# A 512-step RK4 recurrence: blocks of 16 steps against one loop of single steps, sums folded, and chains cut in two

### Which function is being tuned?

```python
def _derivative(q, p, drive, coupling, bias):
    i_couple = jnp.tanh(q) @ coupling.T
    dq = q - q ** 3 / 3.0 - p + drive + i_couple + bias
    dp = EPSILON * (q + ALPHA - BETA * p)
    return (dq, dp)

# one step: drive is x[:, t, :]
dq1, dp1 = _derivative(q, p, drive, coupling, bias)
dq2, dp2 = _derivative(q + 0.5 * DT * dq1, p + 0.5 * DT * dp1, drive, coupling, bias)
dq3, dp3 = _derivative(q + 0.5 * DT * dq2, p + 0.5 * DT * dp2, drive, coupling, bias)
dq4, dp4 = _derivative(q + DT * dq3, p + DT * dp3, drive, coupling, bias)
q_next = clip(q + DT / 6.0 * (dq1 + 2 * dq2 + 2 * dq3 + dq4), -CLAMP, CLAMP)
p_next = clip(p + DT / 6.0 * (dp1 + 2 * dp2 + 2 * dp3 + dp4), -CLAMP, CLAMP)
# out[:, t, :] = x[:, t, :] + q_next; the start is q = p = cond
```

### What does the change do?

The blocks are gone. TensorE, ScalarE and VectorE each run one loop over 512 single steps. x, the start values, the coupling matrix and the bias now come to the kernel laid out as the chip holds them (the arrangement is made on the host), and the result leaves so too; the identity, all transposes of x, of the result and of the matrix, and ScalarE's copies of drive and trace are out. GpSimd works in rounds of 8 steps: it adds bias to x (`forced`), subtracts p (`force`), forms q1 - q0, q2 - q0, m2 + m3 and `last_force`, and adds x to the result. VectorE no longer makes `less_p`, `known` and `dq`: the base of a stage is made from `cubic` and a prepared `ends`, and the last stage's from differences of the q of the stages. Each turn, part sum, sum and tanh of a half is made in two instructions, of two chunks each, and TensorE waits for each of the two before the matmuls that use it. VectorE's loop now ends before `make_rest(1, 0)` where it ended after `make_last(1, 0)`. The core of the diff:

```diff
+            with eng.Fori(0, T) as t:
+                step = eng.snap(t + 1)
+                first, second = eng.snap(t * 2 + 1), eng.snap(t * 2 + 2)
+                for s in range(STAGES):
+
+                    eng.wait_ge(lanes_turned[0][s], second)
+                    eng.wait_ge(act_ready[0][s], first)
+                    for k in range(PIECE):
+                        to_low(s, k)
+                    eng.wait_ge(act_ready[0][s], second)
+                    for k in range(PIECE, PER):
+                        to_low(s, k)
+
+                    eng.wait_ge(lanes_turned[1][s], second)
+                    eng.wait_ge(parts_ready[0][s], step)
+                    for k, w in LOW_TO_HIGH[:BEFORE]:
+                        to_high(s, k, w)
+                    eng.wait_ge(act_ready[1][s], first)
+                    for k in range(PER, PER + PIECE):
+                        to_low(s, k)
+                    eng.wait_ge(act_ready[1][s], second)
+                    for k in range(PER + PIECE, CH):
+                        mm = to_low(s, k)
+                    mm.then_inc(lanes_ready[0][s], 1)
+                    for k, w in LOW_TO_HIGH[BEFORE:]:
+                        to_high(s, k, w)
+                    eng.wait_ge(parts_ready[1][s], step)
+                    for k in range(PER, CH):
+                        for w in range(PARTS):
+                            mm = to_high(s, k, w)
+                    mm.then_inc(lanes_ready[1][s], 1)
...
+            with eng.Fori(0, T) as t:
+                step = eng.snap(t + 1)
+                clips = eng.snap(step + 1)
+                counts = eng.snap(t * 2 + 1), eng.snap(t * 2 + 2)
+                for s in range(STAGES):
+                    after = (s + 1) % STAGES
+                    made = U if s == 3 else Q[s + 1]
+                    for g in range(G):
+                        for i in range(2):
+
+                            eng.wait_ge(q_ready[g][s], counts[i])
+                            eng.activation(of_piece(act_words[after % 2], g, i)[:, :, 0, :], of_piece(made, g, i),
+                                           ACT.Tanh).then_inc(act_ready[g][after], 1)
+                    if s == 3:
+                        eng.wait_ge(q_clipped, clips)
+                    eng.activation(square[after][:, :, :], Q[after][:, :, :], ACT.Square)\
+                       .then_inc(square_ready[after], 1)
...
+            def make_forced(t):
+                eng.tensor_tensor(forced[:, :, :], x_in[:, t, :, :], bias_wide[:, :, :], ALU.add)\
+                   .then_inc(forced_ready, 1)
+
+            def make_force(step):
+                eng.wait_ge(forced_ready, step)
+                eng.wait_ge(p0_ready, step)
+                eng.tensor_tensor(force[:, :, :], forced[:, :, :], p0[:, :, :], ALU.subtract)\
+                   .then_inc(force_ready, 1)
+
+            def add_x(t):
+                eng.tensor_tensor(x_out[:, t, :, :], Q[0][:, :, :], x_in[:, t, :, :], ALU.add)\
+                   .then_inc(out_made, 1)
...
+                for t in range(ROUND):
+                    step = count(r * ROUND + (t + 1))
+
+                    both = count((r * ROUND + (t + 1)) * 2)
+                    for g in range(G):
+                        eng.wait_ge(q_ready[g][0], both)
+                    eng.tensor_tensor(gain_one[:, :, :], Q[1][:, :, :], Q[0][:, :, :], ALU.subtract)\
+                       .then_inc(gain_one_ready, 1)
+
+                    for g in range(G):
+                        eng.wait_ge(q_ready[g][1], both)
+                    eng.tensor_tensor(gain_two[:, :, :], Q[2][:, :, :], Q[0][:, :, :], ALU.subtract)\
+                       .then_inc(gain_two_ready, 1)
+                    eng.wait_ge(m3_ready, step)
+                    eng.tensor_tensor(m_mid[:, :, :], m2[:, :, :], m3[:, :, :], ALU.add).then_inc(m_mid_ready, 1)
+                    eng.wait_ge(p4_ready, step)
+                    eng.tensor_tensor(last_force[:, :, :], forced[:, :, :], p4[:, :, :], ALU.subtract)\
+                       .then_inc(last_force_ready, 1)
+                    next_step = count(r * ROUND + (t + 2))
+                    if not (last and t == ROUND - 1):
+                        after = (t + 1) % ROUND
+                        if after % SOME == 0:
+                            eng.wait_ge(x_loaded[after // SOME], count(r * 16 + (16 if after else 32)))
+                        eng.wait_ge(last_force_ready, step)
+                        make_forced(after)
+                        make_force(next_step)
+                    if t % SOME == 0:
+
+                        eng.wait_ge(stored[t // SOME], count(r * 16 + 16))
+                    eng.wait_ge(q_clipped, next_step)
+                    add_x(t)
+
+            with eng.Fori(0, ROUNDS - 1) as r:
+                take_round(r, False)
+            take_round(ROUNDS - 1, True)
...
+            def make_base(s, step):
+
                 eng.wait_ge(cubic_ready[s], step)
-                eng.scalar_tensor_tensor(known[s][:, :, :], cubic[s][:, :, :], -1.0 / 3.0, less_p[s][:, :, :],
-                                         ALU.mult, ALU.add).then_inc(known_ready[s], 1)
-
-            def make_base(s, of, step):
-
-                eng.scalar_tensor_tensor(base[s][:, :, :], of[:, :, :], AHEAD[s], Q[0][:, :, :],
+                eng.wait_ge(ends_ready[s], step)
+                eng.scalar_tensor_tensor(base[s][:, :, :], cubic[s][:, :, :], -AHEAD[s] / 3.0, ends[s][:, :, :],
                                          ALU.mult, ALU.add).then_inc(base_ready[s], 1)
+
+            def make_end(end, of, far, near, ready):
+                eng.scalar_tensor_tensor(end[:, :, :], of[:, :, :], far, near[:, :, :],
+                                         ALU.mult, ALU.add).then_inc(ready, 1)
 
             def take_lanes(g, s, step):
                 eng.wait_ge(lanes_ready[g][s], step)
-                eng.transpose(of_group(turned, g).rearrange("p c r -> p (c r)"), lanes[g][:, :])\
-                   .then_inc(lanes_turned[g][(s + 1) % STAGES], 1)
+                for i in range(2):
+                    eng.transpose(of_piece(turned, g, i).rearrange("p c r -> p (c r)"),
+                                  lanes[g][:, i * PIECE * LANES:(i + 1) * PIECE * LANES])\
+                       .then_inc(lanes_turned[g][(s + 1) % STAGES], 1)
 
             def sum_parts(s, turns):
 
-                eng.wait_ge(lanes_turned[1][(s + 1) % STAGES], turns)
-                eng.tensor_reduce(current[:, :, :], of_group(turned, 1)[:, :, 0:PARTS * B]
-                                  .rearrange("p c (w b) -> p c b w", b=B), AX_X, ALU.add).then_inc(summed[s], 1)
-
-            def current_of(g):
-                return of_group(turned, 0)[:, :, 0:B] if g == 0 else current[:, :, :]
+                for i in range(2):
+                    eng.wait_ge(lanes_turned[1][(s + 1) % STAGES], turns[i])
+                    eng.tensor_reduce(current[:, i * PIECE:(i + 1) * PIECE, :],
+                                      of_piece(turned, 1, i)[:, :, 0:PARTS * B]
+                                      .rearrange("p c (w b) -> p c b w", b=B), AX_X, ALU.add).then_inc(summed[s], 1)
 
             def add_lanes(g, s, step, turns):
-                if g == 0:
-                    eng.wait_ge(lanes_turned[0][(s + 1) % STAGES], turns)
-                else:
-                    eng.wait_ge(summed[s], step)
                 eng.wait_ge(base_ready[s], step)
                 made = U if s == 3 else Q[s + 1]
-                eng.scalar_tensor_tensor(of_group(made, g), current_of(g), AHEAD[s],
-                                         of_group(base[s], g), ALU.mult, ALU.add).then_inc(q_ready[g][s], 1)
-
-            def make_dq(s, step):
-
-                for g in range(G):
-                    eng.tensor_tensor(of_group(dq[s], g), current_of(g), of_group(known[s], g), ALU.add)\
-                       .then_inc(dq_ready[s], 1)
+                for i in range(2):
+                    if g == 0:
+                        eng.wait_ge(lanes_turned[0][(s + 1) % STAGES], turns[i])
+                        of = of_piece(turned, 0, i)[:, :, 0:B]
+                    else:
+                        eng.wait_ge(summed[s], counts[i])
+                        of = current[:, i * PIECE:(i + 1) * PIECE, :]
+                    eng.scalar_tensor_tensor(of_piece(made, g, i), of, AHEAD[s], of_piece(base[s], g, i),
+                                             ALU.mult, ALU.add).then_inc(q_ready[g][s], 1)
 
...
+            with eng.Fori(0, T) as t:
+                step = eng.snap(t + 1)
+                after = eng.snap(step + 1)
+
+                counts = eng.snap(t * 2 + 1), eng.snap(t * 2 + 2)
+                after_counts = eng.snap(t * 2 + 3), eng.snap(t * 2 + 4)
+
+
+                make_rest(1, 0, counts[1])
+                make_cubic(0, step)
+                eng.wait_ge(force_ready, step)
+                eng.wait_ge(q_clipped, step)
```

(126 more changed lines are left out.)

364 lines of the change are left out of this document (91 added, 273 removed).

### What does the profiler show before the change?

One profiled execution on the slowest core, in us unless ns is written; L12 is line 12 of the kernel. 1 busy time (PEld: TensorE's weight loads), 2 busy tenths in 40 slices (PEclk: granted clock), 3 DMA queues, 4 the chain that ended last, 5 costly groups with the idle time before them and its releaser, 6 DMA issues.

```text
span 7579.7 us, 721114 instructions
## 1 busy us (share of the span) xinstructions
PE 6901.3 (91%) x328265; PEld 6471.1 (85%) x328265; DVE 6229.3 (82%) x38002; ACT 1440.8 (19%) x6924; POOL 0.7 (0%) x6
## 2 busy tenths in 40 slices
PE   8999989899898998989989899898998989999999
PEld 7888888888888888888888888888888888888888
DVE  7888878788787888878888788787887878888888
ACT  1111111111111111111111111111111111111111
POOL 0000000000000000000000000000000000000000
PEclk9999999999999999999999999999999999999999
DMA  1000000000000000000000000000000000000000
GB/s 39 1 9 9 0 9 9 9 9 0 9 9 9 9 0 9 9 9 9 0 9 9 9 9 0 9 9 9 9 0 9 9 9 9 0 9 9 6 6 6
DMA packets 15201, 57.68 MB, mean 8 GB/s; under 512 B 1680, under 2 KB 1688, under 8 KB 15008
## 3 DMA queue, kind: packets, MB, share of 16 engines
q1 hardware_dynamic: 15008, 54.57, 2.8%
HBM read 37.79 MB, written 16.78 MB: 7 GB/s over the span
## 4 chain that ended last, share of the span: by engine, by line
PE 45%; DVE 38%; issue 12%; ACT 3%; DVEq 2%; DMA 0%; SPq 0%; ACTq 0%
PE lanes L202 29%; PE lanes L211 14%; DVE turned L406 4%; DVE act_words L366 3%; ACT act_words L309 3%; DVE current L412 3%; DVE known L396 3%; DVE p L439 2%; DVE cubic L389 2%; DVE base L401 2%; DVE m L435 2%; DVE dq L431 2%; DVE act_words L372 2%; DVE p_open L556 1%; DVE m_all L554 1%
## 5 line engine op out<-in xcount | busy, mean ns | idle before, releaser
L202 PE MATMUL lanes<-whole,act_words 128*8 128x128 f32 x131072 | 4395.1, 274 | 471.9 <-ACT act_words L309 386.4
L202 PEld LDWEIGHTS lanes<-whole,act_words 128*8 128x8 f32 x131072 | 3237.5, 90 | 888.0 <-ACT act_words L309 762.9
L211 PE MATMUL lanes<-parts,act_words 128*24 128x128 bf16 x196608 | 3543.4, 220 | 122.9 <-issue 122.5
L211 PEld LDWEIGHTS lanes<-parts,act_words 128*24 128x24 bf16 x196608 | 3230.2, 93 | 127.7 <-issue 123.3
L309 ACT ACTIVATE act_words<-Q 128x32 f32<-128x32 f32 x3072 | 704.8, 229 | 4521.9 <-DVE Q L425 4521.8
L406 DVE STREAM_TRANSPOSE turned<-lanes 128x128 f32<-128x128 f32 x4096 | 1275.8, 311 | 325.5 <-PE lanes L202 140.5
L366 DVE TENSOR_TENSOR act_words<-act_words 128x32 f32<-128x32 f32 x4098 | 774.0, 189 | 347.4 <-ACT act_words L309 302.1
L372 DVE TENSOR_TENSOR act_words<-act_words 128x32 f32<-128x32 f32 x4098 | 690.1, 168 | 17.5
L435 DVE SCALAR_TENSOR_TENSOR m<-p,Q 128x64 f32<-128x64 f32 x2048 | 433.0, 211 | 265.4 <-issue 262.4
L389 DVE SCALAR_TENSOR_TENSOR cubic<-square,Q 128x64 f32<-128x64 f32 x2048 | 459.0, 224 | 104.7
L412 DVE TENSOR_REDUCE current<-turned 128x32 f32<-128x96 f32 x2048 | 542.2, 265 | 0.0
(11 more groups left out here) (52 smaller groups left out, 1762.8 us busy)
## 6 DMA issues: line engine op xcount, KB each, us to landing
x_in<-in_x SPq DMA_DIRECT2D x32, 512.0 KB, 6.3
x_out<-in_x SPq DMA_DIRECT2D x32, 512.0 KB, 4.9
out<-x_out SPq DMA_DIRECT2D x32, 512.0 KB, 4.2
coupling_rows<-in_L_cond_coupling SPq DMA_DIRECT2D x8, 512.0 KB, 7.0
cond_rows<-in_cond SPq DMA_DIRECT2D x1, 32.0 KB
bias_rows<-in_L_cond_bias SPq DMA_DIRECT2D x1, 4.0 KB
```

The source lines that it names most:

```text
L202: mm = eng.matmul(lanes[0][j * LANES:j * LANES + B, :], act_words[s % 2][:, k, 0, :], whole[:, k, j, :, :].rearrange("p c i -> p (c i)"), ...
L211: mm = eng.matmul(lanes[1][j * LANES:j * LANES + PARTS * B, :], held, parts[w][:, k, j, :, :].rearrange("p c i -> p (c i)"), start=(k, w) ...
```

### How long did it take before?

| | |
|---|---|
| time, median of 3 runs | 7574.52 us (7570.08 to 7576.83) |
| time of the profiled execution | 7581.57 us |
| its span in the profile | 7579.7 us |
| mean granted TensorE clock | 0.988 |
| PE busy | 6901.3 us (91%) |
| PEld busy (weight loads, beside PE) | 6471.1 us (85%) |
| DVE busy | 6229.3 us (82%), 38002 instructions |
| ACT busy | 1440.8 us (19%) |
| POOL busy | 0.7 us |
| chain that ended last | PE 45%, DVE 38%, issue 12%, ACT 3% |

### What happened to the run time?

New time over old: 0.9354, so faster.

The changed kernel took 7083.99 us (median of 4, 7082.89 to 7084.45) against 7573.25 for before on the same chip: ratio 0.9354, 95% interval 0.9337 to 0.937. Its profiled execution spans 7081.1 us.

The account below looks back on a forecast made before the run. The prediction took the stage cycle inside a block and what lies between blocks to bound the kernel. It summed 7575 - 305 (blocks) - 12 (setup) + 155 (steps) to about 7410 us, range 7270 to 7550.

Parts of the forecast that it names:

- the blocks: Between blocks: some 320 us, 10 per boundary, of TensorE idle, transposes and issue; one loop removes nearly all, -305 us.
- setup: Before the steps: setup, estimated at about 44 us, loses its transposes, -12 us.
- the net of a step: Inside a step: -0.55 us at its border against +0.85 from instructions made in two; net +0.3 a step, +155 us.
- The border stage: Stage over the step's border: border moved ahead of tanh's parts, operations dropped; 4.31 to about 3.75 us, -0.55 a step.
- The cut: VectorE's cycle in ordinary stages: half-sized instructions add 0.2 us in each of three, 0.1 in two; +0.85 a step.
- The strongest way to a slower kernel: On VectorE: seven GpSimd operations a step slow its own 0.1 us each, cut costs twice; +360 + 155, about 7925; slower 0.09.

### Why was the prediction wrong, though it had the direction?

**Main cause of the gain: the blocks, as forecast.** The forecast gave 305 us to the 32 blocks of 16 steps and 12 to setup, 317 together. Boundaries, setup and end gave some 325 of the 489 us (what the steps leave; setup 17 of it), the 512 steps 0.32 us each, 164. More than half of the boundaries' part came from having the loop body twice in the code. With the loops of 16 steps in two copies put back and nothing else, the kernel took 247 us more (7331.0 against 7084.0), about 190 of them at the boundaries, 6.2 for each, and code was fetched in 190 packets, as in before's 187, not in 5. The forecast had read the idle times at a boundary without naming what they were. Part of their price was TensorE's clock, which fell to the lower of its levels after idle times of 2.43 to 4.09 us: 0.988 of full speed in the mean before, 0.995 with the loops put back, 1.0 in the changed kernel.

**The step that failed: the net of a step.** The forecast had it grow by 0.3 us, +155 us; it shrank by 0.32, -164. The gap of 319 us is nearly the whole miss of 326. Both of its terms were mis-sized, and a third was missing.

**The border stage, the one over the step's end.** The forecast took 0.55 us off for the loop's end moved ahead of the parts of the tanh and for operations dropped ahead of the turn. In the kernel with whole instructions and each late wait written first, the border stage fell by 0.91, from 4.31 to 3.40 us, while its other stages took before's 3.25. The place of the loop's end is 0.25 of it (whole instructions, 126 us, measured with the late waits second) to 0.37 (cut ones, 187 us): the loop's turn-round, 0.57 us of idle time before, went under the wait for the tanh. The rest, about 0.6 us, is worked out by subtraction. It belongs to the folded sums and to a shorter loop head; neither was run by itself, but with the head's block counts put back the border stage of one step took 3.76 instead of 3.64 us.

**The cut.** The forecast charged 0.85 us a step to making turn, part sum, sum and tanh in two instructions each: 0.2 for each of three stages and 0.1 more for two of them, which in fact adds up to 0.8. That the cut lengthens the cycle was right: with each late wait written first, the cut kernel took 7018.3 and the whole one 6776.4 us, 242 more or 0.47 a step. The size was off, since two half instructions overlap: the two turns take 0.38 us together against 0.32 for one, the two tanh 0.32 against 0.23. The stages grew by 0.03 (no operation between part sum and sum), 0.14, 0.15 and, at the border, 0.16 us, for which the forecast had 0.2, 0.3, 0.3 and nothing.

**What the forecast had not seen: late waits written second.** Ahead of the sum of turn and base, before waited first for the turn, then for the base; the change turned that round. Ahead of TensorE's first matmuls of a stage before waited for the tanh alone; the change put a wait for the low turn ahead of it. With the late wait first in both places the changed kernel took 7018.3 us, 66 less, and with whole instructions 6776.4 instead of 7058.0, 282 less. The two places were not run apart; by the rows of the whole-instruction kernel each has about half, 0.07 us of a stage on VectorE and 0.06 on TensorE. The order nearly hid the cut: with the late waits second whole instructions took 7058.0 us, 26 less than the cut ones. By the rows, that is because the cut kernel's low sum starts 0.41 us after its turn's start in either order, and the whole one's after 0.42 instead of 0.35. So the growth of the ordinary stages from 3.25 to as much as 3.40 us comes from the cut and the order, 0.47 and 0.13 us a step with their part at the border, and not from the folding.

**GpSimd.** The strongest way to a slower kernel was that seven GpSimd operations a step slow VectorE's beside them by 0.1 us each, and that the cut costs twice the estimate. (Its 7925 us does not follow: the cut doubled would add 0.85 x 512 = 435 us and not 155, which makes about 8205.) The slowing is there in the rows: an instruction for the parts of the tanh took 0.30 to 0.31 us beside GpSimd's m2 + m3, where before's take 0.18 to 0.19. In the ordinary stages it stayed hidden, 3.25 us with whole instructions as before, since there VectorE still idles 0.38 to 0.42 us ahead of the turn that ends such a stage. In the border stage of the cut kernel it did not: the second instruction for the parts took 0.30 us beside GpSimd's `force`, where in the whole-instruction kernel it starts together with that and takes 0.15, and the part sum waits behind it. That is nearly all of the 0.16 us by which the border stage grew, an estimate of 0.15 x 512 = 77 of the cut's 242 us; no run took it apart.

The sum of what was measured, per step: -0.92 by folding, loop head and border (14.09 to 13.17), +0.47 by the cut, +0.13 by the waits, -0.32 in all.

### What carries over to other kernels?

In a cycle that runs through hand-overs, write the wait that comes late first and waits long met behind it, and look in the trace which of them became an instruction of its own: here that was worth 282 us of 7058 with whole instructions and 66 of 7084 with cut ones. Before cutting a small operation in two because its consumer could start on the first half, ask which later instruction in program order needs both halves, and what the shifted times will run beside. Keep one copy of a long loop body, and end the loop where the engine would wait anyway. And an experiment that keeps a kernel's counts by raising a semaphore by two can measure the raise and not the edit: compare the hand-over times first.

### What did the runs show of the hardware that was not expected?

- A VectorE instruction that raised its semaphore by two let the waiting one start 0.10 to 0.12 us after its end, one that raised by one 0.03 to 0.04, where one wait stood ahead. Raises and the counts waited for, changed back together from two to one, took the time from 7666.3 to 7058.0 us. ScalarE's tanh raised by two as well in that run, and VectorE's next instruction still followed it after 0.03 us.
- Of two waits ahead of one instruction, the one written second ran as a sequencer instruction. With the late one there, the hand-over took 0.10 to 0.11 us on VectorE and 0.11 on TensorE, else 0.03 to 0.04 and 0.04 to 0.05.
- Entering the other copy of a loop body of some 1280 matmuls and loads (and of ScalarE's and VectorE's loops beside it) cost about 6 us each time, with the drop of TensorE's clock that followed some of the idle times.
- Beside a GpSimd operation some VectorE instructions took longer: one for the parts of the tanh took 0.30 to 0.31 us instead of 0.15 to 0.19 where GpSimd's had started 0.07 to 0.15 us earlier. One that started 0.01 us after GpSimd's took its usual 0.15.
